# The second expert round adds into the rows of the first, in one array

## What was changed

Both rounds scatter into one array `ys`. The scatters of rank 0 write, as before; those of rank 1 are issued with an add, so that the transfer adds its rows to what lies in DRAM. The last stage loads one `yin` for a chunk in place of two, and GpSimd does one addition in place of two.

```diff
-    ys = [nc.dram_tensor(f"ys{r}", [N + 2 * SPARE * P, D], F32, kind="Internal").ap() for r in range(RANKS)]
-    ys_v = [t[0:N, :].rearrange("(b k p) d -> k p b d", p=P, b=B) for t in ys]
+    ys = nc.dram_tensor("ys", [N + 2 * SPARE * P, D], F32, kind="Internal").ap()
+    ys_v = ys[0:N, :].rearrange("(b k p) d -> k p b d", p=P, b=B)
...
-            yin = [[sb(f"yin{r}_{i}", [P, B, D]) for i in range(2)] for r in range(RANKS)]
+            yin = [sb(f"yin{i}", [P, B, D]) for i in range(2)]
...
             def load_in(k, par):
-                for r in range(RANKS):
-                    sp.dma_start(yin[r][par][:], ys_v[r][k]).then_inc(in_loaded[par], 16)
+                sp.dma_start(yin[par][:], ys_v[k]).then_inc(in_loaded[par], 16)
                 sp.dma_start(xin[par][:], x_v[k]).then_inc(in_loaded[par], 16)
...
                     gp.indirect_dma_start(
-                        ys[r], bass.IndirectOffsetOnAxis(ap=xs[slot][:, t, id_of(r)].bitcast(I32), axis=0),
-                        xs[slot][:, t, x_of(r)], None).then_inc(ys_sent[slot], 16)
+                        ys, bass.IndirectOffsetOnAxis(ap=xs[slot][:, t, id_of(r)].bitcast(I32), axis=0),
+                        xs[slot][:, t, x_of(r)], None, compute_op=ALU.add if r else ALU.bypass).then_inc(ys_sent[slot], 16)
...
             def add_in(k, par, i):
-                pool.wait_ge(in_loaded[par], i * 48 + 48)
-                st.done(gp.tensor_tensor(yin[0][par][:], yin[0][par][:], yin[1][par][:], ALU.add))
-                st.wait()
-                gp.tensor_tensor(xin[par][:], xin[par][:], yin[0][par][:], ALU.add).then_inc(in_summed, 1)
+                pool.wait_ge(in_loaded[par], i * 32 + 32)
+                gp.tensor_tensor(xin[par][:], xin[par][:], yin[par][:], ALU.add).then_inc(in_summed, 1)
```

## The computation

```python
xn  = _layernorm(x)
out = x + attention(xn) + ffn(xn)

def ffn(xn):
    gate = softmax(xn @ Wg + bg)
    topk_vals, topk_idx = top_k(gate, 2)          # two experts of eight
    gate_sparse = onehot(topk_idx) * topk_vals / sum(topk_vals)
    y = einsum('bsi,eoi->bseo', xn, We) + be
    return einsum('bseo,bse->bso', y, gate_sparse)
```

## Baseline

| what | before |
|---|---|
| median of 3 runs (lowest to highest) | 803.7 us (798.46 to 806.9) |
| the profiled execution's own time | 805.21 us |
| its span | 803.5 us |
| PE busy | 716.3 us (89%) |
| POOL busy | 480.4 us (60%) |
| DVE busy | 497.5 us (62%) |
| DMA moved | 113.24 MB, mean 141 GB/s |
| scatters to `ys` (line 868) | 144, 149.6 us of POOL |
| `yin` plus `yin` (line 958) | 16, 38.0 us of POOL |
| loads of `yin` | 32 of 512 KB, 5.7 us to landing |

### Its profile

One profiled execution on the slowest core, in us unless ns is written; L12 is line 12 of the kernel. 1 busy time (PEld: TensorE's weight loads), 2 busy tenths in 40 slices (PEclk: granted clock), 3 DMA queues, 4 the chain that ended last, 5 costly groups with the idle time before them and its releaser, 6 DMA issues. The chain is left out here.

```text
span 803.5 us, 16628 instructions
## 1 busy us (share of the span) xinstructions
PE 716.3 (89%) x5389; PEld 603.8 (75%) x5389; DVE 497.5 (62%) x1150; ACT 406.5 (51%) x912; POOL 480.4 (60%) x555
## 2 busy tenths in 40 slices
PE   6889879969999998999998886998998995999994
PEld 3666646659997998898886665998776775999894
DVE  5888857798649469866799402332997003665663
ACT  4777657657579539850254543320454553333331
POOL 3005777397788788101377775440477775687885
PEclk9999989989999999999699999998899998999998
DMA  9503653203222530000466665000266756799996
GB/s 289 199 27 94 179 184 131 86 16 107 93 86 82 164 108 2 2 2 14 118 189 185 199 201 151 1 0 1 80 180 180 213 166 223 236 305 314 308 312 211
DMA packets 90750, 113.24 MB, mean 141 GB/s; under 512 B 8908, under 2 KB 79160, under 8 KB 90424
## 3 DMA queue, kind: packets, MB, share of 16 engines
q1 hardware_dynamic: 76856, 74.43, 31.6%
q0 software_dynamic: 13824, 37.91, 13.1%
HBM read 59.71 MB, written 52.59 MB: 140 GB/s over the span
## 5 line engine op out<-in xcount | busy, mean ns | idle before, releaser
L868 POOL DMA_INDIRECT ys<-xs x144 | 149.6, 1039 | 77.7 <-ACT xs L980 43.6
L1801 PE MATMUL pYb<-we_sb,xsT 128*128 x576 | 148.8, 399 | 7.8 <-issue 5.6
L723 POOL DMA_INDIRECT rows<-ring,place x128 | 126.6, 989 | 43.7 <-issue 41.5
L1801 PEld LDWEIGHTS pYb<-we_sb,xsT 128*128 128x128 f32 x576 | 102.1, 194 | 37.1 <-issue 26.3
L980 ACT ACTIVATE xs<-pYb,xs 128x256 f32<-128x256 f32 x144 | 60.5, 472 | 91.2 <-PE pYb L1801 90.4
L1623 PE MATMUL qb<-wq,qx 128*128 128x392 f32 x256 | 92.6, 512 | 8.2 <-DVE qkv L1231 8.2
L1433 DVE SCALAR_TENSOR_TENSOR Vr<-bank,twoI 128x512 f16<-128x512 f32 x123 | 75.1, 680 | 12.8 <-PE bank L1755 11.6
L1623 PEld LDWEIGHTS qb<-wq,qx 128*128 128x128 f32 x256 | 48.5, 197 | 43.6 <-issue 13.6
L980 ACT ACTIVATE xsT<-pYb 128x512 f32<-128x512 f32 x72 | 43.0, 598 | 53.8 <-PE pYb L1789 53.7
L980 ACT ACTIVATE Xr<-bank 128x512 f16<-128x512 f32 x100 | 56.4, 604 | 15.9 <-PE bank L1734 13.9
L1721 PE MATMUL bank<-Xr,Sr 128*128 128x128 f16 x492 | 52.0, 229 | 5.5 <-ACT Xr L980 2.0
(11 more groups left out here) (246 smaller groups left out, 1645.0 us busy)
## 6 DMA issues: line engine op xcount, KB each, us to landing
xs<-rows SPq DMA_DIRECT2D x144, 129.0 KB, 2.7
yin<-ys SPq DMA_DIRECT2D x32, 512.0 KB, 5.7
ring<-in_x SPq DMA_DIRECT2D x16, 512.0 KB, 8.7
xin<-in_x SPq DMA_DIRECT2D x16, 512.0 KB, 6.5
out<-obuf SPq DMA_DIRECT2D x16, 512.0 KB, 3.4
v_dram<-qkv SPq DMA_DIRECT2D x16, 256.0 KB, 2.6
vin<-v_dram SPq DMA_DIRECT2D x16, 256.0 KB, 6.3
ys<-xs POOLq DMA_INDIRECT x144
```

The source lines that it names most:

```text
L723: gp.indirect_dma_start(rows[r], bass.IndirectOffsetOnAxis(ap=place[:, q, r, t:t + 1], axis=0), ring[q % 3][:, t, columns(r)], None).then_ ...
L868: gp.indirect_dma_start(ys[r], bass.IndirectOffsetOnAxis(ap=xs[slot][:, t, id_of(r)].bitcast(I32), axis=0), xs[slot][:, t, x_of(r)], None) ...
L1801: ins = mm(pYs[n % 2][:, t], xsT[n % 2][:, t, c], we_sb[:, c, bass.ds(at, D)], start=(c == 0), stop=(c == DC - 1))
```

## On the chip

The edit cost 4.0% of the run time.

The changed kernel takes 835.59 us (median of 4 runs, 834.54 to 835.86) against 802.98 us for the kernel before (4 runs, 798.46 to 806.9): the ratio is 1.0404, with a 95% interval of 1.037 to 1.0438. The change makes the kernel 4% slower.

What follows compares the result with a forecast made beforehand. GpSimd was taken to pace the second round, and the loop over loads the last stage, with TensorE binding there after the change. The sum was 803.7 - 18 + 2, about 788 us, range 779 to 815.

Steps and rivals of the forecast that it cites:

- What bounds the second round: Second round: GpSimd sets the pace, scatters every 1.27 us with 0.30 of issue between, 72 times 1.27 = 91 us.
- The price of an adding scatter: Second round: extra GpSimd and transfer cost, neither in the trace, put at about 2 us in the likeliest case.
- The way it named to the other side: Second round: 0.5 us more per scatter on GpSimd or queue adds 36 us, about 822 us; slower by over 1%: 0.22.
- the forecast gain of 18 us: Last stage: 15 chunks times 1.15, some 17 us, plus 1 or 2 us at the end, together about 18.
- The transfer engines' room: Second round: transfers must also read their destination; engines' share of 0.63 leaves room for roughly doubling the scatters' part.
- The gain in the last stage: Last stage: 7.45 us a chunk falls to about 6.3 as TensorE takes over; some 17 us, plus 1 or 2.
- The 5.4 us a chunk: Last stage: the two-chunk loop over loads falls from 14.90 to about 10.8 us, 5.4 a chunk, below TensorE's 6.3.

## Review

### Why the prediction was wrong

**Main cause.** The kernel became slower because an indirect scatter with an add occupies GpSimd for 1.548 us where a writing one takes 0.960, and GpSimd was already the engine that set the pace of the second round: 72 scatters, 0.30 us apart, with the data ready at nearly all of them. 72 x 0.588 = 42.3 us, and the round grew by 43.4, from 97.98 to 141.39 us. With the add alone taken away the kernel took 792.21 us, 43.4 us less, and the scatters were at 0.960 us again. By the scatters of 64 and of 128 rows, about 0.45 us of the 0.588 do not go with the number of rows; what GpSimd does in them no trace shows.

**What bounds the second round: right.** The prediction said that GpSimd sets the pace there and that whatever an adding scatter costs GpSimd more is paid 72 times. That is how it came: after the first scatter of the round its pauses were 0.30 to 0.31 us, before the change and after.

**The price of an adding scatter: the step that failed.** The prediction said that neither price was in the trace, and then put "about 2 us in the likeliest case" into the sum. The measured term is 43 us. The way it named to the other side, 0.5 us more on GpSimd and 822 us, was the right mechanism at nearly the right size, but it stood as the exception, with a chance of 0.22 for a kernel slower by over 1%. Nothing in the profile made an unchanged instruction the likeliest case. The rows showed that GpSimd spends time for each scatter and that the round has no slack; a different operation with an unknown price belonged into the middle of the range, and the question worth asking first was what price eats the gain. At the forecast gain of 18 us that is 18 / 72 = 0.25 us a scatter; at the measured 11.7 us it is 0.16 us.

The Trainium skill, in the page DMA: Bandwidth & Descriptors, section SWDGE vs HWDGE vs iDMA, says that transfers issued from GpSimd have their descriptors computed by software there, and that accumulating during a transfer is tied to that path. The runs agree as far as they go: with half the bytes in each adding scatter GpSimd's time stayed at 1.548 us, so it does not go with the bytes moved. That fits time spent on preparing the transfer; no trace looks inside the instruction.

**The transfer engines' room: too small, and hidden.** The prediction saw room for about a doubling of the scatters' part at a share of 0.63. An adding scatter took about 1.09 us of all 16 engines where a writing one took 0.34, about three times as much, and the share went to 0.86. It still did not set the pace: with half of each row's bytes left out the share was 0.65, and the kernel took 835.49 us all the same.

**The gain in the last stage: right mechanism, size too large.** The prediction took a load and an addition out of the loop over two chunks, and let TensorE take over at about 6.3 us a chunk, for 17 us over 15 chunks and 1 or 2 us at the end. TensorE did take over, with no gap left, but at 6.91 us a chunk, and the stage gained 11.7 us, all of it between the first chunk and the last; from the last write of `obuf`, the output of a chunk, to the end of the span it was 4.67 us before and 4.66 after. The mis-sized term is TensorE's work for a chunk. The prediction divided 95.95 us of busy time by 16 chunks, and got 6.0; but the window of 111 us starts at 692, when TensorE had finished two of the 16, as the second `obuf` starts at 692.38. It holds the work of about 14: 95.95 / 14 = 6.85. The floor stood in the trace before, in its first two `obuf`, ahead of the loads' limit, 6.91 us apart, with TensorE busy without a gap around them:

```profile
685.47 1.23 DVE L1577 TENSOR_TENSOR obuf<-pOut,xin 128x1024 f32<-128x1024 f32 x1 [1.20 <-PE pOut L1927]
...
692.38 1.22 DVE L1577 TENSOR_TENSOR obuf<-pOut,xin 128x1024 f32<-128x1024 f32 x1 [0.52 <-PE pOut L1927]
```

```profile
core 0: us, PE busy (x) PEld busy (x) DVE busy (x) ACT busy (x) POOL busy (x), PEclk, DMA share, GB/s
...
683.50:698.50 15.00, 15.00 (x135) 15.00 (x134) 8.97 (x9) 5.34 (x10) 8.94 (x9) 1.00 0.73 230
```

The 5.4 us a chunk that the prediction gave the loop over the loads cannot be read from these runs, as TensorE binds first.

### What to carry to other kernels

Before one instruction is exchanged for a richer form, see whether its engine paces the stage: where it follows itself with only its own issue gap, every tenth of a microsecond is paid at full count, and the break-even price (gain divided by count) is the number to work out first. A price that no row shows belongs into the forecast as an open number, not as next to nothing. A stage that an engine could be bound by is best priced from a stretch in which it already is (two iterations with that engine busy throughout). Where busy time is divided by a count, the count must be that of the iterations whose work lies in the window.

### What the runs showed of the hardware

An adding scatter also holds the transfer engines about three times as long, which stayed hidden behind GpSimd. The transfer view of the second round in the changed kernel (590 to 700 us; queue, packets, MB, share of 16 engines; then the issues):

```profile
q0 software_dynamic: 8368, 7.62, 59.2%
q1 hardware_dynamic: 7330, 6.73, 25.6%
...
xs<-rows SPq DMA_DIRECT2D x50, 129.0 KB, 3.2
ys<-xs POOLq DMA_INDIRECT x60, 4.1
```

and that of the kernel whose second round writes (590 to 655 us):

```profile
q0 software_dynamic: 2340, 6.37, 26.4%
...
ys<-xs POOLq DMA_INDIRECT x50
```

That is 0.592 x 110 / 60 = 1.09 us of all 16 engines for an adding scatter and 0.264 x 65 / 50 = 0.34 us for a writing one, with 139 packets in place of 47. The bytes moved for a scatter are the same (7.62 / 60 and 6.37 / 50 = 0.127 MB), and the HBM bytes of the whole profile, 51.32 MB read and 52.59 MB written, are the same with the add and without it: if the add reads its destination, that read is not in these counts. The loads of `xs` beside it need 0.256 x 110 = 28.2 us in the same window, 0.56 us for each of 50 tiles. By these numbers a pair of adding tiles takes 2 x 1.09 + 2 x 0.56 = 3.3 us of transfers, more than the 97.98 / 36 = 2.72 us that a pair had in the round before. So an estimate, which no run tried, and which takes each transfer's time as it was here: even if GpSimd paid nothing for the add, the transfers would have slowed the round by about 36 x 0.58 = 21 us, still more than the last stage gained.

Most of a scatter's time on GpSimd does not depend on its rows, as far as 64 and 128 rows show it: 128 rows in place of 64 add 0.063 us to a writing one of 0.897 us, and 0.134 us to an adding one of 1.414 us.
